# Second attention of a fused decoder layer: the rotary addition moved from GpSimd to VectorE through PSUM, the low half of the head outputs from VectorE to TensorE and ScalarE

**Trace summary.** The page is one execution under the profiler, slowest core; times in us unless marked ns, Lnnn a source line. Parts: engine busy times, 40 slices in busy tenths (PEclk is TensorE's granted clock), DMA queues, the critical chain, the costliest instruction groups (busy, mean ns, idle before and its releaser), DMA issues. The chain is left out here.

```text
span 2716.6 us, 28388 instructions
## 1 busy us (share of the span) xinstructions
PE 2243.1 (83%) x9928; PEld 1002.8 (37%) x9928; DVE 1844.1 (68%) x2565; ACT 1301.6 (48%) x2221; POOL 1229.2 (45%) x596
## 2 busy tenths in 40 slices
PE   3567566889978888889977888889978889799989
PEld 1221112445543223444543223444544223455544
DVE  5678885899964654898974663899974663644431
ACT  5455454565542554555542455555543355243431
POOL 2677871798831011598733011499753011211121
PEclk7777777899988899899987899899987999899989
DMA  5676422422223112322215102322215002211111
GB/s 200 176 219 215 159 71 59 147 82 94 90 56 79 44 30 65 133 81 90 93 41 97 40 12 82 112 88 89 89 44 118 32 13 82 83 58 62 62 59 62
DMA packets 74365, 238.47 MB, mean 88 GB/s; under 512 B 10912, under 2 KB 27808, under 8 KB 55024
## 3 DMA queue, kind: packets, MB, share of 16 engines
q1 hardware_dynamic: 48880, 152.76, 18.7%
q10 hardware_dynamic: 25344, 83.90, 9.5%
HBM read 190.35 MB, written 41.68 MB: 85 GB/s over the span
## 5 line engine op out<-in xcount | busy, mean ns | idle before, releaser
L2116 DVE TENSOR_REDUCE nm<-PS 128x1 f32<-128x512 f32 x512 | 333.3, 682 | 205.2 <-PE PS L1010 203.8
L1604 POOL TENSOR_TENSOR ys<-ys,region 128x1024 f32<-128x1024 f32 x128 | 340.7, 2662 | 109.3 <-DVE region L1825 109.3
L1615 POOL TENSOR_TENSOR region<-region 128x1024 f32<-128x1024 f32 x128 | 365.3, 2856 | 49.8 <-DMA region<-xd_d 20.3
L1498 ACT ACTIVATE region<-PS 128x1024 f32<-128x1024 f32 x256 | 258.1, 1022 | 239.5 <-PE PS L1021 234.8
L413 PE MATMUL PS<-ht,pair 128*128 128x512 bf16 x768 | 303.0, 394 | 77.9 <-ACT region L1295 23.4
L1657 POOL TENSOR_TENSOR region<-region 128x512 f32<-128x512 f32 x128 | 225.5, 1776 | 197.9 <-DVE region L1847 197.9
L1821 DVE TENSOR_TENSOR_SCAN region<-region 128x1024 f32<-128x1024 f32 x96 | 306.0, 3187 | 0.0
L415 PE MATMUL PS<-ht,pair 128*128 128x512 bf16 x768 | 302.6, 394 | 0.0
L414 PE MATMUL PS<-ht,pair 128*128 128x512 bf16 x768 | 302.4, 394 | 0.0
L1010 PE MATMUL PS<-region 96*128 96x512 bf16 x512 | 216.4, 430 | 85.0 <-DVE nm L2116 82.5
L1021 PE MATMUL PS<-region 99*128 99x512 bf16 x512 | 206.1, 423 | 38.8 <-ACT region L1498 37.0
(11 more groups left out here) (225 smaller groups left out, 4213.5 us busy)
## 6 DMA issues: line engine op xcount, KB each, us to landing
pair<-pair_d SPq DMA_DIRECT2D x96, 1024.0 KB, 5.2
region<-xd_d ACTq DMA_DIRECT2D x128, 256.0 KB, 3.4
pair<-chunks ACTq DMA_DIRECT2D x24, 1024.0 KB, 7.6
pair_d<-pair ACTq DMA_DIRECT2D x24, 1024.0 KB, 4.8
region<-stk_d SPq DMA_DIRECT2D x120, 128.0 KB, 5.8
stk_d<-region SPq DMA_DIRECT2D x20, 384.0 KB, 3.2
xt<-x SPq DMA_DIRECT2D x4, 1024.0 KB, 6.3
x_d<-xt SPq DMA_DIRECT2D x4, 1024.0 KB, 4.4
```

The costliest lines, as they stand in the source:

```text
L1498: nc.scalar.activation(pt1[:, n % 2, q - 1:q + 1], src, ACT.Exp, scale=SCALE1).then_inc(*Bf.one())
L1604: nc.gpsimd.tensor_tensor(y, y, mem.bx[:, i % 2], ALU.add).then_inc(s_["y_acc"], 1)
L1615: nc.gpsimd.tensor_tensor(mem.bx[:, i % 2], mem.du[:, NE * u:NE * (u + 1)], mem.bb[:, s % 2].unsqueeze(1).to_broadcast([P, NE, S]), ALU.mu ...
L2116: nc.vector.tensor_reduce(nm1[:, c % 2, i:i + 1], src, AX.X, ALU.max, negate=True).then_inc(*Af.one())
```

**Starting point.**

| what | value |
|---|---|
| median of 3 runs (lowest, highest) | 2718.55 us (2712.76, 2720.65) |
| the profiled execution, its span | 2718.42 us, 2716.6 us |
| TensorE busy | 2243.1 us, 83% of the span |
| VectorE busy | 1844.1 us, 68% |
| ScalarE busy | 1301.6 us, 48% |
| GpSimd busy | 1229.2 us, 45% |
| mean granted TensorE clock | 0.898 of full speed |
| line 1657, rotary addition on GpSimd | 128 of them, 225.5 us |
| line 1821, the scan with 128 x 1024 elements | 96 beside the second attention, 306.0 us |

**Computes.**

```python
def _rotate_half(x):
    x1, x2 = jnp.split(x, 2, axis=-1)
    return jnp.concatenate((-x2, x1), axis=-1)
...
    q = (h @ wq + bq).reshape(b, s, H, HD).transpose(0, 2, 1, 3)
    k = (h @ wk + bk).reshape(b, s, H, HD).transpose(0, 2, 1, 3)
    v = (h @ wv + bv).reshape(b, s, H, HD).transpose(0, 2, 1, 3)
...
    q = q * cos + _rotate_half(q) * sin
    k = k * cos + _rotate_half(k) * sin
    scores = jnp.einsum('bhqd,bhkd->bhqk', q, k) / math.sqrt(HD)
...
    probs = jax.nn.softmax(scores.astype(jnp.float32), axis=-1).astype(q.dtype)
    out = jnp.einsum('bhqk,bhkd->bhqd', probs, v)
    out = out.transpose(0, 2, 1, 3).reshape(b, s, H * HD)
    return out @ wo + bo
```

**Modification.** Only blocks with a scan beside the attention change. There `rope_in` on VectorE makes the two half passes first, then the pass with the cosine, whose result is written back into the PSUM bank that it read, and then adds that bank and `rother` into the queries or keys (`qr`) itself. The bank is counted free after this addition. GpSimd's rotary additions are gone, and `scores` waits for VectorE's count. `out_lo` on VectorE is gone as well: TensorE subtracts the bf16 high half from bank 7 by a product with a negative identity (`negb`, `subtract_hi`), placed ahead of the third transpose, once ScalarE has written the high half; ScalarE then writes the low half from bank 7, after it has evicted the third transpose. `negb` moves to a place in SBUF that the second attention leaves alone.

```diff
 NUNIT = NU * DS
+POOL_ROPE = ()
 SCAN_BESIDE = [[]] + [list(range(NU * _s, NU * (_s + 1))) for _s in range(DS)]
 _n = NUNIT
 assert _n == NUNIT
...
             return PS[:, 2, 0:P] if t == 0 else PS[:, 2, P:3 * P] if t == 1 else PS[:, 1 + t, 0:P * (t + 1)]
-        negb, _ = carve(at_on + 3 * S, [P], BF16)
+        negb, _ = carve(at_hm + KC * S + S, [P], BF16)
         def split_bank(n):
             return PS[:, SPLIT_BANKS[n % len(SPLIT_BANKS)]]
...
             mine = list(range(NCH_ALONE)) if alone else list(range(NCH_ALONE, NCH)) if first else []
             fxt = ht if alone or first else htx
+            by_pool = POOL_ROPE if scan_beside else (0, 1)
+            by_dve = [w for w in range(2) if w not in by_pool]
             spa = spa_alone if alone else spa_later
...
                     def scores(h):
-                        pe.wait_ge(s_["rope_f"], 2 * (h + 1))
+                        if by_pool:
+                            pe.wait_ge(s_["rope_f"], len(by_pool) * (h + 1))
+                        for w in by_dve:
+                            pe.wait_ge(s_["a_free"], a_pos["qk", h, w] + 1)
                         for u in range(2):
                             bank_b()
                             for j in range(2):
...
                                                         pt[:, at + P * kt:at + S], start=kt == 0,
                                                         stop=kt == TURNS[-1][-1])
                         last.then_inc(s_["o_full"], 1)
+
+                    def subtract_hi(h):
+
+                        pe.wait_ge(s_["o_hi"], h + 1)
+                        nc.tensor.matmul(PS[:, 7], negb, op_at(h // G2)[:, 0, h % G2], start=False, stop=True,
+                                         skip_group_check=True).then_inc(s_["o_rest"], 1)
                     def project_out(g, t):
                         n = CHUNK_AT["wo", g]
...
                                 project_out(*wos[1])
                             elif ahead:
                                 project_qk(s + 1, 0 if wos else 1)
+                            if s >= 3 and scan_beside:
+                                subtract_hi(s - 3)
                             if turning:
                                 turn(s - 2, 2)
                             for w in range(2 - len(wos), 2 if ahead else 0):
...
                                                      bias=col("bv2", h)).then_inc(s_["o_hi"], 1)
                             if 2 <= s < H2 + 2:
                                 turn_out(s - 2, 2)
+                            if s >= 3 and scan_beside:
+                                act.wait_ge(s_["o_rest"], h + 1)
+                                nc.scalar.activation(op_at(h // G2)[:, 1, h % G2], PS[:, 7], ACT.Identity,
+                                                     bias=col("bv2", h)).then_inc(s_["o_lo"], 1)
                             if joined and s == STEPS - 2:
                                 inv_root(lnx, STATS_X)
                             if joined and s == STEPS - 1:
...
                         for s in range(STEPS):
                             if s:
                                 inputs(scans[s])
-                            for w in range(2 if s < H2 else 0):
-
-                                pool.wait_ge(s_["rope_in"], 2 * s + w + 1)
+                            for i, w in enumerate(by_pool if s < H2 else ()):
+
+                                pool.wait_ge(s_["rope_in"], len(by_pool) * s + i + 1)
                                 pool.wait_ge(s_["a_free"], a_pos["qk", s, w] + 1)
                                 if s >= 2:
                                     pool.wait_ge(s_["b_full"], 2 * (s - 1))
...
                         src = full_a()
-                        if s:
-                            dve.wait_ge(s_["rope_f"], 2 * (s - 1) + w + 1)
+                        if s and w in by_pool:
+                            dve.wait_ge(s_["rope_f"], len(by_pool) * (s - 1) + by_pool.index(w) + 1)
                         bias = col("bk2" if w else "bq2", s)
-                        nc.vector.scalar_tensor_tensor(rp[:, w], src, bias, ropet[:, 0], ALU.add,
-                                                       ALU.mult).then_inc(*own.one())
                         half = P // 2
+                        if w in by_pool:
+                            nc.vector.scalar_tensor_tensor(rp[:, w], src, bias, ropet[:, 0], ALU.add,
+                                                           ALU.mult).then_inc(*own.one())
                         for a, z in ((0, half), (half, 0)):
-                            sem = Af.one() if z == 0 else (s_["rope_in"], 1)
+                            sem = own.one() if w in by_dve else Af.one() if z == 0 else (s_["rope_in"], 1)
                             nc.vector.scalar_tensor_tensor(
                                 rother[w][a:a + half], halves(src)[z:z + half], bias[z:z + half],
                                 halves(ropet[:, 1])[z:z + half], ALU.add, ALU.mult).then_inc(*sem)
+                        if w in by_dve:
+                            dve.wait_ge(*own.now())
+                            nc.vector.scalar_tensor_tensor(src, src, bias, ropet[:, 0], ALU.add,
+                                                           ALU.mult).then_inc(*own.one())
+                            dve.wait_ge(*own.now())
+                            if s >= 2:
+                                dve.wait_ge(s_["b_full"], 2 * (s - 1))
+                            nc.vector.tensor_tensor(halves(qr[:, s % 2, w]), halves(src), rother[w],
+                                                    ALU.add).then_inc(*Af.one())
                     def out_lo(h):
...
                                 inverse_sums(s - 1)
                             if len(wos) > 1:
                                 add_out(*wos[1])
-                            if 3 <= s < STEPS - 1:
+                            if s >= 3 and not scan_beside:
                                 out_lo(s - 3)
                             for i in units:
                                 scan(i)
...
                                 dve.wait_ge(s_["w_full"], len(W_AT))
                                 norm_root(lnx)
                                 norm_rows(lnx, xt, xn)
-                            if s == STEPS - 1:
-                                out_lo(s - 3)
                             if joined and s == STEPS - 1:
                                 features_next()
                             for t in range(T if s == STEPS - 1 else 0):
```

More of the change, by code:

```diff
@@ L212 @@
 rope_lo nmax2 exp2 sum_inv p_norm o_hi o_lo router_in router_exp comb hm_hi hm_lo x_added dve_own
-pe_split pe_lo neg_ident act_own m_full g_free gelu y_free w_full w_free x2_out x2_in
+pe_split pe_lo neg_ident o_rest act_own m_full g_free gelu y_free w_full w_free x2_out x2_in
 """.split()
```

**Predicted.** No engine share told the bound: GpSimd's work plus scans set steps 2 to 6, TensorE's stalls counted later. Gains of 9.3 us in batch 0 and 11.7 in batches 1 and 2, 32.7 in all: 2718.4 - 32.7 = 2686 us; range 2668 to 2712.

**Effect.** Run time went down by 1.4%.

The changed kernel takes 2679.11 us (median of four runs, 2678.82 to 2680.12), the kernel before 2715.9 beside it (2712.76 to 2720.65): a ratio of 0.9864 with a 95% interval of 0.9848 to 0.988. That is 1.4% faster, clear of the noise, 7 us under the forecast of 2686 and inside its range. The profiled execution took 2678.82 us, its span is 2676.9.

The account below looks back on a forecast made before the run.

Parts of the forecast that it names:

- Steps 2 to 6: Early attention steps (one head enters per step): GpSimd's work plus two scans, 15.17 us against 16.05, gaining 4.4 a batch.
- the rival of dear writes: VectorE's rotation: writing a PSUM bank in place costs 0.54 us more a pass; 2704 us in all, chance 0.10.
- the port's order: Second scan starts before GpSimd's addition in steps 2 to 6; the rival had the addition first, 2709 us, chance 0.10.
- Steps 8 to 14: Later steps, with value and output projections on TensorE: VectorE's step put at 16.7 us against 16.19 before.
- The stall: TensorE's first q/k run after steps 7 and 11 waits 2.72 and 2.78 us in batch 0; forecast as used up.
- Rotation, maxima, scan, product, addition: 55.05 + 11.6 = 66.65: VectorE's time from the q/k run after step 7, with step 11 starting at 55.05, through step 11's addition: 66.65 us.
- TensorE alone: TensorE's four steps between the q/k runs after steps 7 and 11, without the stall: 66.7 us against 68.60.
- Both come to the same: VectorE's 66.65 us and TensorE's 66.7 match after step 7; gain 1.9 us in batch 0, 3.2 in batches 1 and 2.
- The steps from 11 to 15: Up to step 15's start: 56.7 us becomes 55.05 in batch 0, 57.9 in batch 1; gains 1.7 and 2.9.
- The end: Tail from step 15: step 15 is 0.45 us longer, then 1.7 gained around step 17's statistics.
- With an output addition ahead of the second scan GpSimd's next addition gets in first: From step 7 on, GpSimd's addition (2.4 us) precedes VectorE's second scan, within a 16.7 us step.
- The slower rival: Hand-over of the output half: TensorE waits for ScalarE, up to 2.0 us in steps 7 to 15; 2740 us, chance 0.08.

Follow-up runs that it names:

- scan_mid: Changed kernel with the second scan issued straight after the first product in steps 8 to 10 and 12 to 14 only; 2659.7 us, ratio 0.979 to the kernel before.
- rot_only: Changed kernel with the output's low half back on VectorE ahead of the second scan, so only the rotation moves; 2732.9 us, ratio 1.0061 to the kernel before.
- lo_behind: rot_only with VectorE's low half placed behind the second scan's product instead of ahead of the scan; 2724.9 us, ratio 1.0025 to the kernel before.
- low_only: Changed kernel with the rotary additions back on GpSimd, so only the output's low half moves; 2694.1 us, ratio 0.992 to the kernel before.
- sub_late: Changed kernel with TensorE's subtracting product moved from ahead of the third transpose to the end of the step; 2687.0 us.
- scan_first: Changed kernel with the second scan issued straight after the first product in all steps with fewer than two output tiles; 2683.5 us.
- rot_early: Changed kernel with the rotary additions on VectorE up to step 6 and on GpSimd from step 7; 2677.6 us.

**Why the prediction was right, and where not.**

- **Steps 2 to 6: right.** 15.14 us (forecast 15.17) against 16.05. The PSUM pass takes 0.76 (forecast 0.78), all 96 of them, so the rival of dear writes is out; the second scan goes first in all of them, so the port's order held; step 7 took 17.45. The q/k run after step 7 comes 4.3, 3.9 and 3.6 us earlier in the three batches, for 4.4; the forecast left out step 1, which takes 0.6 us more than before (14.73 for 14.13). The sum for the rival of dear writes had a slip: four steps of 16.7 + 1.08 are 71.1 us and not 68.75, so its 2704 was too low.
- **Steps 8 to 14: mis-sized.** "Rotation, maxima, scan, product, addition: 55.05 + 11.6 = 66.65" was 68.69 in batch 0 (604.63 to 673.32) and 68.16 in batch 1. VectorE's step is 17.05 and not 16.7: from start to start the rotation takes 6.05 (forecast 5.98), the first scan 2.31 (2.2), product, GpSimd's addition and the second scan 5.83 (5.77), and the last product 1.25 (1.17). Four such steps are 68.2. The stall was halved and not used up. In batch 0 nothing was gained in this cycle, for a forecast of 1.9; in batch 1 1.66 for 3.2. The steps from 11 to 15 took 56.26 in both, for 55.05.
- TensorE alone, forecast at 66.7, was near: 68.16 less the two waits of 1.13 and 1.04 us in batch 1 is 66.0. But "Both come to the same" was wrong: VectorE was 2.2 us longer in each such cycle, and that lies in what scan_mid took out.
- **The end: mis-sized the other way.** From step 15 on 3.9 to 4.5 us were gained, for 1.7 less 0.45. Windows of this tail in batch 0, before and after (the clock is the third number from the end):

```profile
734.64:795.74 61.10, 47.02 (x195) 25.17 (x195) 44.78 (x62) 27.28 (x56) 27.74 (x11) 0.86 0.11 38
```

```profile
729.58:786.81 57.23, 46.80 (x202) 24.85 (x201) 43.62 (x59) 30.78 (x62) 23.19 (x9) 0.91 0.13 46
```

  Two tails can be compared at the same clock of 0.94, one of the kernel before (its second profile, batch 0) and one of the changed kernel (its second profile, batch 2):

```profile
735.58:793.46 57.88, 43.18 (x191) 23.75 (x195) 44.72 (x62) 27.28 (x56) 27.75 (x11) 0.94 0.13 41
```

```profile
1949.99:2006.16 56.17, 45.68 (x202) 24.12 (x201) 43.66 (x59) 30.90 (x62) 23.23 (x9) 0.94 0.13 45
```

  Here the change is worth 1.7 us, near the forecast's 1.25. What the other tails show beyond that is put down to the clock, which was 0.86 in five of the six tails before and 0.91 in five of the six after. That the change itself raised it is likely, but not shown.
- **The sum.** Attentions: 8.6, 11.4 and 11.4 us less in the first profiles, for 9.3, 11.7 and 11.7. The cycles from step 7 to step 15 fell short by some 3 us a batch, and the end gave as much more. That these two errors cancel is luck, so the total is right for a reason that is only half right. The spans of the first profiles differ by 39.7 us; the 8.3 us of them that lie outside the attentions stand in no step of the forecast, and they put the result 7 us under it.
- **What no step of it saw:** the two halves depend on each other. The forecast has the 4.4 us of steps 2 to 6 as the rotation's own. rot_only shows the rotation by itself with a loss of 13 to 18 us in the attentions, as the low half between product and second scan is what lets GpSimd start first, and lo_behind shows no gain either. low_only shows the low half by itself with 27 to 32 us in the profiles and 23 by the medians, most of the whole. The forecast's sentence "With an output addition ahead of the second scan GpSimd's next addition gets in first" names the mechanism for steps 7 on, but was not applied to the low half in that place.
- **The slower rival** (hand-over): the forecast cost this wait at nothing, with 1.3 us to spare, and had "no wait of TensorE at the new product" among its signs of being right. The wait was 25.9 us in 22 of 48 products. None of it is on the path in steps 8 to 14 (sub_late); at the end it is open.

**What to carry to other kernels.**

Where two engines exclude each other, read who starts first, not only how long each is busy: a pass of 0.7 us in front of a scan cost 1.7 us a step, and issuing the scan first, in the steps where VectorE set the pace, was worth some 20 us in all. Where a reciprocal that TensorE waits for came behind the scan, the same order gave all of it back (scan_first). A change of several parts should be priced part by part and also without each part, as one part can hold the other's gain; and a total that comes out right should still be compared stretch by stretch, since here two errors of some 3 us a batch cancelled.

**What the runs showed of the hardware that was not expected.**

- The clock granted after the same wait differs. The q/k run after step 7 began after 2.92 or 2.93 us of idle time in rot_early's three batches and was granted 0.71, 0.50 and 1.00 in its first 5 us; after 1.45 us in the changed kernel it was 0.66 in batch 0 and 1.00 in batches 1 and 2. Full speed is 2.4 GHz, and 0.50 is the lower level, 1.2 GHz. In the changed kernel a run that had the lower level for a part (0.76 over the whole) took 7.07 us in place of 5.38, as these windows show (the runs after steps 7 and 11 of batch 0; the clock is the third number from the end):

```profile
604.60:611.70 7.10, 7.07 (x25) 2.91 (x26) 6.97 (x6) 1.92 (x4) 6.96 (x3) 0.76 0.09 31
673.30:678.70 5.40, 5.38 (x25) 2.45 (x26) 5.33 (x4) 1.92 (x4) 5.26 (x2) 1.00 0.22 48
```

- VectorE's addition takes 0.69 us from PSUM and SBUF (96 of 96) and 0.69 from two SBUF tiles where GpSimd doesn't hold it up (33 of 96). The estimate ahead of the result, 0.1 us a step less from SBUF by the Trainium skill's page ("VectorE: DVE Perf Modes", "The TRN2 errata"), isn't borne out for 512 columns.
- Stretches with the same code differed by up to 11 us in sum between fourteen profiles (1791.0 to 1802.2), as much as many a change is worth.
